# Two operations of VectorE moved to ScalarE, the last tile cut in two column halves, and new orders on every engine, in a fused decoder block

### Which function is being tuned?

```python
def attn(x):                                   # x is normalised
    r = silu(x @ Wr); f = sigmoid(x @ Wf); c = silu(x @ Wc)
    # h[t] = f[t] * h[t-1] + (1 - f[t]) * c[t], as an associative scan over the 256 rows
    return r * rmsnorm(h, ln_scale) @ Wo

def xattn(a, ctx):                             # a is normalised
    theta = einsum('ld,bdt->btl', theta_w, ctx) + theta_b
    phi = einsum('ld,bdt->blt', phi_w, a) + phi_b
    p = softmax(theta @ phi)                   # 512 x 512 per batch
    g = einsum('ld,bdt->btl', g_w, a) + g_b
    t = einsum('bts,bsl->blt', p, g)           # 128 x 512 per batch
    t = (t - mean(t)) * rsqrt(var(t) + 1e-5) * ln_gamma + ln_beta   # over the whole of t
    return out_w @ relu(t) + out_b + ctx

def ffn(x, weight, bias, gamma, beta):
    w_q = clip(round(weight / (mean(abs(weight)) + 1e-5)), -1, 1)
    return layernorm(x, gamma, beta) @ w_q.T + bias

x = x + attn(norm(x)); x = x + xattn(norm(x), ctx); x = x + ffn(x)
```

### What does the change do?

- ReLU of the attention's 128 x 512 tile, and the four row means of the last normalisation (128 x 1 each), are issued by ScalarE instead of VectorE.
- The feed of the last tile of batch 1 is computed in two halves of 256 columns, each in a bank of its own; the third residual and the store of that tile follow in the same halves.
- The lists of operations of all four compute engines are in a new order. In the last stage, the upper feed of tile (1, 0) comes behind the transposition of tile (1, 1), on VectorE residual_2(1, 1) comes ahead of norm(1, 0), and on GpSimd rstd(1, LN3) comes ahead of both fin_sum of batch 1. The orders of the stages before are shown for TensorE and, from the first residual on, for VectorE; elsewhere they are changed in the same manner (which weights are split when, and where the steps of the scan stand between each other).

```diff
...
         bias_sums = turned_z(0, 1)
         quant_sum = mixed(1, 1)[:, 0:1]
 
+        fed_half = lambda half: bank(1, 2 + half)[:, half * S:(half + 1) * S]
...
+            def store_half(half):
+                sp.wait_ge(done[1].res, 2 * ST + 2 + half)
+                cut = slice(half * S, (half + 1) * S)
+                sp.dma_start(out[:, 1, 1, cut], B[1].fin[:, 1, cut]).then_inc(stored, 16)
...
-            sp.wait_ge(stored, 16 * BATCHES * ST)
+            store_half(0)
+            store_half(1)
+
+            sp.wait_ge(stored, 16 * (BATCHES * ST + 1))
 
...
             sum_tiles(0)
+            w_low(O, 1)
             rh_low(0, 0)
-            ctx_low(1)
             rh_low(0, 1)
+            theta_low(0)
+            beta_low()
             m_rstd(0)
-            beta_low()
             sum_tiles(1)
-            ctx_plus(0, 0)
+            is_below(0)
             rstd(0, LN2)
             m_rstd(1)
-            is_below(0)
-            theta_low(0)
+            ctx_plus(0, 0)
+            ctx_plus(0, 1)
+            ctx_plus(1, 0)
             rstd(1, LN2)
-            ctx_plus(1, 0)
+            is_below(1)
             theta_low(1)
-            is_below(1)
             ctx_plus(1, 1)
-            ctx_plus(0, 1)
             is_below(2)
             is_below(3)
             t_rstd(0)
             t_rstd(1)
             fin_sum(0, 0)
+            fin_sum(0, 1)
             rstd(0, LN3)
-            fin_sum(0, 1)
+            rstd(1, LN3)
             fin_sum(1, 0)
-            rstd(1, LN3)
             fin_sum(1, 1)
 
...
+            def relu(b):
+                act.wait_ge(done[b].t_aff, 2)
+                act.activation(B[b].gt[:, :], B[b].gt[:, :], ACT.Relu).then_inc(done[b].relu, 1)
+
+            def z_mean(b, s):
+
+                act.wait_ge(done[b].res, ST + s + 1)
+                act.activation(B[b].mv[:, s, 0:1], B[b].z_sum[:, s:s + 1], ACT.Copy, scale=-1.0 / D).then_inc(done[b].mv, 1)
 
...
             g_out(1)
             pt_copy(0, 0)
             exp(1, 0)
-            exp(1, 1)
             pt_copy(0, 1)
             pt_copy(0, 2)
+            pt_copy(0, 3)
+            exp(1, 1)
             exp(1, 2)
-            pt_copy(0, 3)
             exp(1, 3)
             scale_prob(1, 0)
             scale_prob(1, 2)
...
             pt_copy(1, 1)
             pt_copy(1, 2)
             pt_copy(1, 3)
+            relu(0)
+            z_mean(0, 0)
+            square_z(0, 0)
             z_high(0, 0)
-            square_z(0, 0)
+            z_mean(0, 1)
+            relu(1)
             square_z(0, 1)
+            z_mean(1, 0)
             z_high(0, 1)
-            z_high(1, 0)
+            z_mean(1, 1)
             square_z(1, 0)
             square_z(1, 1)
+            z_high(1, 0)
             z_high(1, 1)
 
...
+            def feed_half(half):
+                cols = slice(half * S, (half + 1) * S)
+                if half == 0:
+
+                    pe.wait_ge(done[1].res, ST + 2)
+                for k in range(KT):
+                    pe.wait_ge(done[1].z_hi, 2)
+                    pe.matmul(fed_half(half), B[1].x_hi[:, k, P:2 * P], wq[:, k, cols], start=(k == 0), stop=False)
+                for k in range(KT):
+                    pe.wait_ge(done[1].z_lo, 2)
+                    mm = pe.matmul(fed_half(half), B[1].x_lo[:, k, P:2 * P], wq[:, k, cols], start=False, stop=(k == KT - 1))
+                mm.then_inc(done[1].feed, 1)
+
...
             gate_slices(0, C, (1, 3), range(2, KT), c_half, done[0].c_mm)
-            candidate(1, 0)
             forget_gate(1, 0)
             forget_gate(1, 1)
-            candidate(1, 1)
             forget_gate(1, 2)
             forget_gate(1, 3)
+            candidate(1, 0)
+            candidate(1, 1)
             candidate(1, 2)
             candidate(1, 3)
             r_gate(0, 0)
             r_gate(0, 1)
             r_gate(0, 2)
-            r_gate(0, 3)
             r_gate(1, 0)
             r_gate(1, 1)
+            r_gate(0, 3)
             r_gate(1, 2)
             r_gate(1, 3)
+            theta(0)
+            mean_abs()
             sum_squares(0)
-            theta(0)
+            mix_upper(0, 0)
+            mix_lower(0, 0)
             mix_upper(0, 1)
-            mix_upper(0, 0)
-            mean_abs()
-            mix_lower(0, 0)
             mix_lower(0, 1)
+            theta(1)
             mix_upper(1, 0)
             sum_squares(1)
             mix_upper(1, 1)
             mix_lower(1, 0)
             mix_lower(1, 1)
-            theta(1)
             phi(0)
             values(0)
             score_upper(0, 0)
+            score_lower(0, 0)
             score_upper(0, 1)
-            score_lower(0, 0)
             score_lower(0, 1)
             score_upper(0, 2)
-            score_upper(0, 3)
             score_lower(0, 2)
             phi(1)
+            score_upper(0, 3)
             score_lower(0, 3)
             values(1)
             score_upper(1, 0)
+            score_lower(1, 0)
             score_upper(1, 1)
-            score_lower(1, 0)
             turn_prob(0, 0)
             score_lower(1, 1)
-            score_upper(1, 2)
             turn_prob(0, 1)
-            score_lower(1, 2)
             turn_prob(0, 2)
             turn_prob(0, 3)
+            score_upper(1, 2)
             score_upper(1, 3)
+            score_lower(1, 2)
             score_lower(1, 3)
             attend(0, 0)
             attend(0, 1)
...
             attn_out(1, 1)
             turn_z(0, 1)
             feed_lower(0, 0)
+            feed_upper(0, 1)
             turn_z(1, 0)
-            feed_upper(0, 1)
-            feed_upper(1, 0)
             feed_lower(0, 1)
             turn_z(1, 1)
+            feed_upper(1, 0)
             feed_lower(1, 0)
-            feed_upper(1, 1)
-            feed_lower(1, 1)
+            feed_half(0)
+            feed_half(1)
 
...
-            def relu(b):
-                dve.wait_ge(done[b].t_aff, 2)
-                dve.tensor_scalar(B[b].gt[:, :], B[b].gt[:, :], 0.0, None, ALU.max).then_inc(done[b].relu, 1)
...
-            def z_mean(b, s):
-
-                dve.wait_ge(done[b].res, ST + s + 1)
...
+            def residual_3_half(half):
+                cut = slice(half * S, (half + 1) * S)
+                dve.wait_ge(done[1].feed, 2 + half)
+                dve.scalar_tensor_tensor(out=B[1].fin[:, 1, cut], in0=fed_half(half), scalar=B[1].rstd[:, 1:2],
+                                         in1=B[1].fin[:, 1, cut], op0=ALU.mult, op1=ALU.add).then_inc(done[1].res, 1)
...
             residual_1(0, 1)
             threshold()
+            rh_low(1, 0)
+            stat(0, 0, LN2)
+            stat(0, 1, LN2)
             mean_var(0, 0, LN2)
-            stat(0, 1, LN2)
             mean_var(0, 1, LN2)
-            rh_low(1, 0)
+            mean_square(1)
             rh_low(1, 1)
-            mean_square(1)
             norm(0, 0, LN2)
             norm(0, 1, LN2)
             residual_1(1, 0)
             stat(1, 0, LN2)
             residual_1(1, 1)
+            mean_var(1, 0, LN2)
             stat(1, 1, LN2)
-            mean_var(1, 0, LN2)
             mean_var(1, 1, LN2)
-            ternary(0)
             phi_low(0)
             norm(1, 0, LN2)
+            ternary(0)
             norm(1, 1, LN2)
             row_max(0, 0)
             row_max(0, 1)
             row_norm(0, 0)
             row_max(0, 2)
             row_norm(0, 1)
+            scale_prob(0, 1)
             row_max(0, 3)
             row_norm(0, 2)
             phi_low(1)
             row_norm(0, 3)
-            scale_prob(0, 1)
             scale_prob(0, 3)
             ternary(1)
             row_max(1, 0)
...
             t_var(0)
             t_gamma(0)
             t_norm(0)
-            relu(0)
             t_stats(1)
             residual_2(0, 0)
             t_square(1)
-            z_mean(0, 0)
             t_shift(1)
             norm(0, 0, LN3)
             t_var(1)
             t_gamma(1)
             residual_2(0, 1)
             t_norm(1)
-            z_mean(0, 1)
-            relu(1)
+            norm(0, 1, LN3)
             bias_sum()
-            norm(0, 1, LN3)
             z_low(0, 0)
             residual_2(1, 0)
             var_eps(0)
-            z_mean(1, 0)
+            residual_2(1, 1)
             norm(1, 0, LN3)
             z_low(0, 1)
-            residual_2(1, 1)
-            z_mean(1, 1)
+            var_eps(1)
+            norm(1, 1, LN3)
+            residual_3(0, 0)
             z_low(1, 0)
-            norm(1, 1, LN3)
-            var_eps(1)
-            residual_3(0, 0)
             residual_3(0, 1)
             z_low(1, 1)
             residual_3(1, 0)
-            residual_3(1, 1)
+            residual_3_half(0)
+            residual_3_half(1)
```

More of the change, by code:

```diff
@@ L251, in _ @@
             store(1, 0)
-            store(1, 1)
-            sp.wait_ge(stored, 16 * BATCHES * ST)
+            store_half(0)
+            store_half(1)
+            sp.wait_ge(stored, 16 * (BATCHES * ST + 1))
```

(101 more changed lines are left out.)

### What did one profiled run look like?

One profiled execution on the slowest core, in us unless ns is written; L12 is line 12 of the kernel. 1 busy time (PEld: TensorE's weight loads), 2 busy tenths in 40 slices (PEclk: granted clock), 3 DMA queues, 4 the chain that ended last, 5 costly groups with the idle time before them and its releaser, 6 DMA issues.

```text
span 106.5 us, 1846 instructions; the slowest of 8 cores (104.7 to 106.5 us)
## 1 busy us (share of the span) xinstructions
PE 98.8 (93%) x610; PEld 83.2 (78%) x610; DVE 79.7 (75%) x225; ACT 53.4 (50%) x97; POOL 58.3 (55%) x70
## 2 busy tenths in 40 slices
PE   2989999999999999999999999999999989999920
PEld 2988899999999999997878869688748447677700
DVE  0027799647998999989989776778774779999820
ACT  1302985664397546584620019899987004326200
POOL 5004000299679999999585968975600202487500
PEclk9999999999999999999999999999999999999996
DMA  2889999999995100000000000000000000000542
GB/s 62 133 117 386 392 256 312 226 222 366 283 315 219 77 0 6 0 0 3 0 3 0 6 0 0 0 3 0 0 0 0 0 0 0 0 0 6 196 150 48
DMA packets 3465, 10.08 MB, mean 95 GB/s; under 512 B 512, under 2 KB 512, under 8 KB 3200
## 3 DMA queue, kind: packets, MB, share of 16 engines
q1 hardware_dynamic: 3024, 9.18, 30.4%
q10 hardware_dynamic: 432, 0.79, 2.2%
HBM read 8.92 MB, written 1.05 MB: 94 GB/s over the span
## 4 chain that ended last, share of the span: by engine, by line
PE 86%; DMA 6%; DVE 3%; issue 0%; ACT 0%
PE tree L835 7%; DMA x<-x_dram 6%; PE bank L695 5%; PE bank L693 5%; PE bank L697 5%; PE bank L753 4%; PE bank L761 4%; PE bank L755 3%; PE tree L797 3%; PE tree L786 3%; PE tree L652 3%; PE bank L826 3%; PE bank L708 2%; PE bank L876 2%; PE tree L876 2%; PE tree L708 2%
## 5 line engine op out<-in xcount | busy, mean ns | idle before, releaser
L284 POOL TENSOR_TENSOR small<-small,minus_half 128x2 f32<-128x2 f32 x5 | 4.3, 854 | 12.1 <-DVE small L1016 11.0
L1010 DVE BATCH_NORM_STATS2 small<-x 128x6 f32<-128x512 f32 x8 | 5.4, 677 | 7.2 <-DMA x<-x_dram 7.1
L652 PE MATMUL tree<-avg 128*128 128x128 f32 x48 | 7.8, 329 | 2.4 <-POOL centre L266 2.1
L652 PEld LDWEIGHTS tree<-avg 128*128 128x128 f32 x48 | 7.2, 239 | 2.7 <-POOL centre L266 2.1
L695 PE MATMUL bank<-x_hi,wr_lo 128*128 128x256 f32 x32 | 9.0, 282 | 0.0
L697 PE MATMUL bank<-x_lo,wr_hi 128*128 128x256 f32 x32 | 9.0, 282 | 0.0
L693 PE MATMUL bank<-x_hi,wr_hi 128*128 128x256 f32 x32 | 9.0, 281 | 0.0
L360 POOL TENSOR_SCALAR gt<-raw_b,thr 128x512 f32<-128x512 f32 x4 | 6.3, 1566 | 3.0 <-DVE wq L1056 3.0
L835 PE MATMUL tree<-pt,gx 128*128 128x512 f32 x16 | 7.5, 602 | 0.0
L321 POOL TENSOR_TENSOR small<-small,minus_half 128x1 f32<-128x1 f32 x2 | 1.1, 568 | 10.9 <-DVE small L1237 10.9
L353 POOL TENSOR_TENSOR r<-x,lt 128x512 f32<-128x512 f32 x4 | 5.5, 1378 | 2.7 <-DVE lt L1062 2.7
(11 more groups left out here) (210 smaller groups left out, 343.6 us busy)
## 6 DMA issues: line engine op xcount, KB each, us to landing
raw_b<-wc_dram SPq DMA_DIRECT2D x2, 512.0 KB, 10.5
prob<-wr_dram SPq DMA_DIRECT2D x2, 512.0 KB, 11.1
ctx<-ctx_dram SPq DMA_DIRECT2D x2, 512.0 KB, 14.2
raw_a<-wo_dram SPq DMA_DIRECT2D x2, 512.0 KB, 11.7
raw_b<-wq_dram SPq DMA_DIRECT2D x1, 1024.0 KB, 16.5
lt<-lt_dram SPq DMA_DIRECT2D x1, 1024.0 KB, 19.6
out_dram<-r SPq DMA_DIRECT2D x4, 256.0 KB, 3.1
x<-x_dram SPq DMA_DIRECT2D x3, 256.0 KB, 9.1
```

What stands on the lines that cost most here:

```text
L652: pe.matmul(theta_bank(1)[:, 0:P], avg[:, :], avg[:, :], start=True, stop=True)
L1010: dve.bn_stats(B[b].raw[:, s, 0:6], B[b].x[:, s, :]).then_inc(done[b].raw, 1)
```

### How fast was the old version?

| | before |
|---|---|
| time, median of 2 runs | 109.53 us (108.86, 110.2) |
| time of the profiled execution | 108.35 us |
| its span on the slowest core (all cores 104.7 to 106.5 us) | 106.5 us |
| TensorE busy | 98.8 us (93%) |
| VectorE busy | 79.7 us (75%) |
| GpSimd busy | 58.3 us (55%) |
| ScalarE busy | 53.4 us (50%) |
| TensorE busy between 90 and 100 us | 10.0 of 10 us |
| VectorE busy between 90 and 100 us | 9.45 of 10 us |
| highest DMA rate in a slice of the page | 392 GB/s |
| granted TensorE clock, mean of each core | 0.991 to 1.000 |

### What happened to the run time?

The edit cost 1.2% of the run time.

The changed kernel takes 110.06 us, the median of 11 runs (109.49 to 111.19), and the kernel before, run beside it, 108.87 us, the median of 10. The ratio is 1.0115 with a 95% interval of 1.0084 to 1.0146: 1.25 us slower, or 0.9 to 1.6. The first two runs of the kernel before had given 109.53 us, so the forecast also started from a base 0.66 us too high.

A forecast was written before the change was run, and what follows sets the result against it. The prediction took TensorE to set the time up to the last residual at 101.85 us, with savings in the tail. It summed 109.53 - 0.65 - 0.15 = 108.7 us, range 107.4 to 109.8.

The forecast's parts named there:

- The step that failed: Most new orders act before the last residual at 101.85 us, moving work among engines ahead of TensorE; no saving given.
- The strongest way to the other side: An operation in its new place, for instance ScalarE's mean, holds an in-order engine; TensorE stalls some 1.5 us, giving 110.3 us.
- ReLU and means on ScalarE, counted as zero: Attention output some 0.25 us later, absorbed before VectorE's statistics of batch 1; four means cost two hand-overs each; zero counted.
- the hand-over: Passing ReLU's work to ScalarE between 83 and 89 us: about 0.1 us, besides 0.59 us for the operation.
- Column halves, 0.65 us: At the tail, the halved last residual and halved last store together save 0.65 us.
- The residual's 0.32 us: The last residual has half the columns, an estimated 0.43 us instead of 0.75 us, saving 0.32 us.
- the halved store's 0.33 us: The last store has half the bytes, 128 KB; at 392 GB/s that is 0.33 us less to move.
- The 16 matmuls of 256 columns, counted as free: In the last tile's feed, 16 matmuls at 0.12 us take 1.92 us against twice 0.95 us today: zero.
- Better orders may close short waits: Before 89 us, better orders may close short waits of TensorE, saving 0.15 us.

### Why was the prediction wrong?

The prediction was 108.7 us (107.4 to 109.8), 0.8 us faster than 109.53; measured were 110.06 us beside 108.87. So the direction was wrong as well. From the base measured with it, the same sum would have given 108.1 us; the base, 0.66 us too high, hid a third of the miss. The step that failed: the prediction held that the new orders only move work among engines that run ahead of TensorE, and put no cost for them into its sum.

- **The new orders are the main cause.** The time between the first gate matmul and the last one (the stretch) grew from 90.53 to 91.65 us, 1.12 us, on lists that do the same work. With three places of the new orders undone or eased (one scaling of the softmax and one variance step on VectorE, one sum on GpSimd) and all else of the change kept, it was 90.43 us, and the time 109.54 us beside 109.28 (ratio 1.0036, 0.9998 to 1.0075). With the same two places on VectorE and another order of GpSimd's sums, the kernel took 108.80 us beside 108.83 (ratio 0.9989, 0.9951 to 1.0027), so the slowdown of 1.15% was gone. The largest of the three is 0.72 us up to the first attention product: VectorE's scaling of a probability tile, 0.49 us by itself, was put where GpSimd's sum of ctx and x runs, took 1.41 us, and stood ahead of the maximum on which the last exponential, and then TensorE, waited. With that sum moved away and VectorE's list untouched it took 0.49 us again and the 0.72 us were gone there; with the scaling alone moved back behind the maximum the stretch was 91.06 us and the kernel took 109.14 us beside 108.83.
- **What VectorE and GpSimd do to each other was missing from the sum.** Their operations were added up one engine at a time. In this kernel each of the slow cases on VectorE starts inside a GpSimd sum over SBUF tiles and ends 0.03 to 0.6 us behind it. This is what the Trainium skill states on the page "SBUF — State Buffer", section "Who interferes with whom": the two engines share one pair of ports under an exclusive lock, which VectorE needs in a 2-port mode, or with two inputs in SBUF while GpSimd reads SBUF, and the later one stands still. With that rule the traces agree: 1.41 for 0.49 us, 0.96 for 0.16 us, 1.68 for 0.75 us and 1.17 for 0.74 us, and 1.72 for 1.27 us on GpSimd where VectorE had begun first. The held operations end 0.1 to 0.2 us sooner than the recorded end of the sum plus their own time; GpSimd's recorded ends are rough.
- **The strongest way to the other side had the form right, and the operation wrong.** It said that an operation in its new place holds an in-order engine and TensorE stalls for some 1.5 us. It named ScalarE's means; the holders were VectorE's scaling, var_eps(0) (the variance step of batch 0) beside the sums, and var_eps(1), which waits for ScalarE's squares with a norm behind it that TensorE needs. From the first turned tile to the last matmul the changed kernel took 13.71 us (before 13.13), 13.39 us with var_eps(1) and that norm swapped, and 13.08 us with GpSimd's sums also parted around var_eps(0). The time given for this way, 110.3 us (108.7 + 1.5 is 110.2), was near the measured 110.06 and stood outside the range; the nearness is luck, since its 1.5 us were worked out from no row and its base was too high.
- **ReLU and means on ScalarE, counted as zero: right within 0.1 us.** The ReLU took 0.63 us, with 0.03 us for the hand-over that was put at about 0.1, and VectorE's idle time behind it grew from 0.54 to 1.00 us instead of the chain. From the first attention product to the first turned tile the changed kernel needs 12.50 us, the one before 12.68, and the stretch of 90.43 us above, 0.10 us under that of before, holds both moves. No run had them alone.
- **Column halves, 0.65 us: the sum was mis-sized.** The residual's 0.32 us measured 0.26 us. For the halved store's 0.33 us, the landing was 0.38 us shorter in one execution with the halves alone, but not in the changed kernel (2.73 us, before 2.59). The 16 matmuls of 256 columns, counted as free, do take about the same time by themselves (four groups of 0.48 us in the changed kernel, two of 0.93 to 1.02 us before), but with the halves alone they cost 0.27 us, because the first half needs the low part of the tile earlier. With the halves alone the kernel gained 0.43 us of 109.28 (0.05 to 0.81).
- **"Better orders may close short waits", 0.15 us: unfounded.** Between the attention product and the first turned tile the changed kernel is 0.18 us shorter, but 0.11 us of it only goes with the late scores: with the scaling moved back the part takes 12.61 us, 0.07 less than before.

The longer stretch (1.12 us), the shorter way from the last matmul to the issue of the last store (0.26 us less) and the landing (0.14 us more) add up to 1.0 us of the measured 1.25 us, inside its interval of 0.9 to 1.6. What stays open is the landing, the time behind the last store's issue. It lies between 1.9 and 3.9 us on the cores of these executions, so the medians of one execution do not size it. Over the executions that the ratios use, the core in the middle took 106.42 us on average before, 105.98 us with the halves alone, where stretch and issue leave 0.01 us, and 106.41 us in the kernel with the stretch of 90.43 us, where they leave 0.36 us less. So the end of the first seems to have become shorter, and something outside the stretch took the gain of the second. In the changed kernel, and in the one with the stretch of 90.43 us, the store of the tile ahead goes out about 1.1 us ahead of the last half; with the halves alone and in the kernel before it is 1.6 us. That this crowding lengthens the landing fits the 3.19 us of the kernel with the stretch of 90.43 us and its time of 109.54 us, but at the same 1.1 us the kernel with norm(1, 1) ahead of var_eps(1) landed in 2.37 us. No run changed the distance alone, so it is not shown.

### What carries over to other kernels?

When VectorE and GpSimd both work near a chain, read each new order in pairs: what runs on the other engine at that moment decides whether an operation takes 0.5 or 1.4 us, and moving the neighbour away only helps if it lands beside something with slack, or beside operations with an input in PSUM, which ran at full speed here. A collision off the chain costs nothing: in the kernel with the stretch of 90.43 us one norm still took 1.19 instead of 0.74 us, and TensorE did not wait. An operation whose own input comes late (var_eps behind ScalarE's squares) belongs behind those that the bottleneck engine waits for. And cutting the last piece in two brings forward the moment at which each of its inputs is needed; have them ready first.

### What did the runs show of the hardware that was not expected?

A tiny operation is held as well as a wide one: a VectorE step on 2 numbers per partition took 0.96 us beside GpSimd's sums and 0.16 us otherwise. The profile counts the held time as busy: VectorE shows 80.2 us (79.7 before, 78.7 in the kernel with the stretch of 90.43 us), though two ReLUs of 0.43 us and four means of about 0.15 us had left it, and the view by line names no wait ahead of the held scaling. What gives it away is one instance much longer than its three equals (1403 ns, the median of the four is 486). VectorE operations with an input in PSUM passed beside the same sums at full speed. In the changed kernel, core 2, a low part (0.68 us) and a third residual (0.74 us) run inside two sums that take their usual 1.27 us each:

```profile
100.18 2.54 POOL L362 TENSOR_TENSOR r<-x,lt 128x512 f32<-128x512 f32 x2
...
100.24 0.68 DVE L1293 TENSOR_TENSOR x_lo<-bank,x_hi 128x512 fp32r<-128x512 f32 x1
...
100.83 0.74 DVE L1307 SCALAR_TENSOR_TENSOR r<-bank,small,r 128x512 f32<-128x512 f32 x1
```
